# A transformer layer on eight cores: the opening warming call with 7 matmuls in place of 16

## What was changed

The first call of `warm_up`, ahead of the turning of the first tokens, makes 7 matmuls in place of 16. Nothing else differs.

```diff
@@ -769,7 +769,7 @@
                         last.then_inc(out_ready, 1)
 
 
-            warm_up(16)
+            warm_up(7)
             turn_tokens(range(QT))
             pe.wait_ge(silu_ready_c, 1)
             pe.wait_ge(mod_first_loaded, 16)
```

## What the kernel has to compute

```python
mod = (_silu(L0_c) @ L0_wmod).reshape(L0_c.shape[0], 6, 1, -1)
sa, ca, ga, sb, cb, gb = (mod[:, 0], ...)
h = _layernorm(x, axis=-1) * (1 + ca) + sa          # x: (16, 256, 256)
x = x + ga * _L0_attn_ref(h, w_qkv, w_o)            # 16 heads of 128
h = _layernorm(x, axis=-1) * (1 + cb) + sb
x = x + gb * _L0_ffn_ref(h, ...)
```

## The kernel as it stood

| what | value |
|---|---|
| time, median of 2 runs | 247.53 us (247.52 to 247.54) |
| the profiled execution's own time | 248.0 us |
| its span, slowest core (core 1) | 246.2 us |
| spans of all cores | 244.9 to 246.2 us |
| TensorE busy (matmuls) | 239.1 us, 97% of the span |
| TensorE weight loads | 233.7 us, 95% |
| VectorE, ScalarE, GpSimd busy | 71%, 60%, 57% |
| share of TensorE in the chain that ended last | 78% |
| mean granted TensorE clock, cores 0 to 7 | 1.000, except core 1 with 0.998 |

### Profiler output for the unedited kernel

How to read it: one execution, slowest core, us unless ns; L and a number is a source line. 1 busy time by engine, 2 the same in 40 slices (tenths; PEclk the granted TensorE clock), 3 DMA queues, 4 the chain that set the end, 5 groups by cost and what they waited for, 6 DMA issues and landing times.

```text
span 246.2 us, 5347 instructions; the slowest of 8 cores (244.9 to 246.2 us)
## 1 busy us (share of the span) xinstructions
PE 239.1 (97%) x1930; PEld 233.7 (95%) x1930; DVE 174.2 (71%) x391; ACT 148.6 (60%) x396; POOL 141.1 (57%) x153
## 2 busy tenths in 40 slices
PE   7899999999999999999999999999999999999994
PEld 7799999999989999999999999999999999999993
DVE  3656789889777587888987885989565774333393
ACT  2187888888986777686577677636346223223330
POOL 3165698888884655444535429798777834333320
PEclk9999999999999999999999999999999999999999
DMA  6999434355354000220200000232200001000001
GB/s 151 293 289 316 150 108 144 94 170 173 89 138 118 3 1 0 88 85 4 85 3 0 1 3 3 87 108 65 85 3 0 3 0 44 3 0 5 0 0 43
DMA packets 5930, 18.17 MB, mean 74 GB/s; under 512 B 912, under 2 KB 1552, under 8 KB 5776
## 3 DMA queue, kind: packets, MB, share of 16 engines
q1 hardware_dynamic: 5616, 17.77, 23.6%
q10 hardware_dynamic: 288, 0.07, 0.1%
HBM read 17.31 MB, written 0.52 MB: 72 GB/s over the span
## 4 chain that ended last, share of the span: by engine, by line
PE 78%; DVE 9%; ACT 4%; DMA 4%; issue 2%; SPq 0%; DVEq 0%; ACTq 0%
PE ps_s L139 6%; PE ps_s L141 5%; PE ps_s L140 5%; PE ps_o L139 5%; PE ps_o L141 5%; PE ps_o L140 5%; PE ps_k L139 4%; PE ps_q L139 4%; PE ps_q L141 4%; PE ps_q L140 4%; PE ps_k L141 4%; PE ps_k L140 4%; DMA raw_chunk<-heads 4%; PE ps_v L139 3%; PE ps_v L141 3%; PE ps_v L140 3%
## 5 line engine op out<-in xcount | busy, mean ns | idle before, releaser
L1519 POOL TENSOR_TENSOR wsum_lo<-wsum,wsum_hi 128x256 fp32r<-128x256 f32 (+1 forms) x24 | 22.2, 926 | 34.5 <-ACT wsum_hi L939 34.5
L1179 DVE TENSOR_REDUCE negmax<-ps_s 128x2 f32<-128x512 f32 x32 | 21.9, 688 | 13.4 <-PE ps_s L141 13.2
L1510 POOL TENSOR_TENSOR qk_lo<-raw_chunk,qk_hi 128x512 fp32r<-128x512 f32 x16 | 20.7, 1291 | 11.3 <-ACT qk_hi L899 11.3
L1555 POOL TENSOR_TENSOR first_weighted<-glu,weightT 128x256 f32<-128x256 f32 x14 | 10.8, 773 | 25.4 <-DVE glu L1308 25.4
L939 ACT CAST wsum_hi<-wsum 128x256 fp32r<-128x256 f32 (+1 forms) x24 | 11.5, 478 | 21.7 <-DVE wsum L1194 21.7
L922 ACT ACTIVATE probs<-ps_s,negmax 128x256 f32<-128x256 f32 x48 | 22.7, 477 | 2.6 <-DVE negmax L1179 2.6
L1510 POOL TENSOR_TENSOR vo_lo<-raw_chunk,vo_hi 128x512 fp32r<-128x512 f32 x16 | 20.6, 1293 | 4.2 <-ACT vo_hi L899 4.2
L1510 POOL TENSOR_TENSOR late_lo<-raw_chunk,late_hi 128x512 fp32r<-128x512 f32 x14 | 19.3, 1391 | 1.1 <-DVE chosen_by_rank L1273 1.1
L139 PE MATMUL ps_s<-pair_hi 128*128 128x256 f32 x64 | 18.5, 289 | 0.2 <-DVE wsum L1194 0.2
L141 PE MATMUL ps_s<-pair_hi,pair_lo 128*128 128x256 f32 x64 | 18.1, 283 | 0.0
L140 PE MATMUL ps_s<-pair_lo,pair_hi 128*128 128x256 f32 x64 | 18.1, 282 | 0.0
(11 more groups left out here) (342 smaller groups left out, 1013.2 us busy)
## 6 DMA issues: line engine op xcount, KB each, us to landing
raw_chunk<-heads SPq DMA_DIRECT2D x15, 512.0 KB, 5.0
raw_chunk<-ffn SPq DMA_DIRECT2D x12, 512.0 KB, 4.5
mod_rest_sb<-mod_rest SPq DMA_DIRECT2D x1, 1024.0 KB, 10.9
x_sb<-x_tok SPq DMA_DIRECT2D x2, 256.0 KB, 3.4
mod_first_sb<-mod_first SPq DMA_DIRECT2D x1, 512.0 KB, 7.1
raw_chunk<-heads SPq DMA_DIRECT2D x2, 256.0 KB, 8.4
x2T<-x_chan SPq DMA_DIRECT2D x1, 512.0 KB, 13.6
yT<-y_out SPq DMA_DIRECT2D x3, 128.0 KB, 2.3
```

The costliest lines, as they stand in the source:

```text
L1179: nc.vector.tensor_reduce(negmax[:, j * QT:(j + 1) * QT], score_bank(i, j)[:].rearrange("p (q s) -> p q s", q=QT), AX.X, ALU.max, negate=T ...
L1510: nc.gpsimd.tensor_tensor(lo, source, hi.bitcast(F32), ALU.subtract).then_inc(w_lo_ready, 1)
L1519: nc.gpsimd.tensor_tensor(wsum_lo[:, columns(i)], flat[:, columns(i)], wsum_hi[:, columns(i)].bitcast(F32), ALU.subtract).then_inc(wsum_lo ...
L1555: nc.gpsimd.tensor_tensor(target[:], glu[k][:], weightT[b][:, k, :], ALU.mult).then_inc(weighted[k], 1)
```

## A guess before measuring

TensorE was taken to wait early for tokens, weights and DMA, and to be nearly full later. Slow passes (2.2 us) less waits (about 1 and 0.3), plus projections (0.2 to 1): 247.5 + 1.4 = 248.9 us, range 247.5 to 250.4.

## Timing with the edit

Slower: a run takes 0.74% more time than it did.

With seven matmuls the kernel takes 249.56 us (median of 11 runs) against 247.53 us (median of 10). The ratio is 1.0074, 95% interval 1.0059 to 1.0089, so the change costs 1.8 us (1.5 to 2.2). The medians, 2.0 us apart, take in one execution of each kernel that fell into a slower state (264.49 and 266.92 us); the ratio goes by the others alone. The profiled execution took 249.56 us; its slowest core spans 247.8 us, all cores 246.5 to 247.8 us.

A forecast was written before the change was run, and what follows sets the result against it.

The forecast's parts named there:

- Taking matmuls away wins nothing: Opening call: nine matmuls fewer free time nothing can use; transposes some 0.5 us sooner, but modulation still waits for its DMA.
- The seven matmuls end too early: Opening call: at about 0.22 us a slow pass, 14 passes end near 4.8 us, before TensorE speeds up.
- What the slow passes cost: Between 8.90 and 11.6 us: 16 modulation passes, 4 transposes, 2 warming passes, about 0.1 us more each, some 2.2 us.
- waits take up about 1.3 us of it: Around the start of the projections: waits of about 1 us before 12.14 us and 0.3 us behind absorb part.
- projections add 0.2 to 1 us: First projections: speed rises only near 13.7 us, so a few projection matmuls run slowly, adding 0.2 to 1 us.
- nearly all reaches the end: After the projections: TensorE is busy 5.77 of 6 us, so nearly all the delay reaches the end, 248.9 us.
- A price per matmul: Opening call, rival in the experiments: each matmul left out costs 0.2 us, so none at all gives 250.8 us; no chance given.
- only the idle time between the call and the turning of the tokens costs: Before the turning, rival in the experiments: seven matmuls started later recover nearly all, 247.5 to 247.9 us; no chance given.
- Late tokens: Token landing, rival in the experiments: tokens at 7.10 us are the cause, so wider matmuls leave 249.4 us; no chance given.

## Review

### Why the prediction was right, and where two of its steps missed

**Main cause.** The call of seven matmuls ends (5.08 us) before TensorE has sped up to stay. So the passes that lie on the path to the first projections run at the lower speed. On the slowest core these are all 22: 8 of the first modulation product, 4 transposes, 8 of the second product, 2 of the small second warming call. From the start of the first product to the first projections the median core needs 4.56 us in place of 2.44. These 2.12 us are the loss; behind them the median core is some 0.3 us shorter than before. By the ratio of the times, 1.0074 (1.0059 to 1.0089), the cost is 1.8 us: 249.56 us against 247.53. With seven matmuls of twice the columns, which keep TensorE working 4.75 to 6.21 us in place of 3.36, the second modulation product is back at 1.06 us on all cores, and the ratio to the kernel with sixteen is 0.9987 (0.9970 to 1.0003). The Trainium skill, "TensorE: Matmul & The Clock Gate", section "Part 1: The HAM clock gate", says that warming is a matter of time and not of a number of matmuls. The run with the wider matmuls agrees: the same seven, working 4.75 us or more in place of 3.36, lose nothing.

**Taking matmuls away wins nothing: right.** The prediction said that the freed time ends in the wait for the modulation weights. The first product starts at 8.86 us before and 8.90 us after (medians of eight cores); on three cores of the kernel after it was the tokens, not these weights, that came last.

**The seven matmuls end too early: right for six of the eight cores.** The prediction put their end near 4.8 us, at 0.22 us a pass; it was 5.08. On cores 3 and 7 the first turning took 0.67 us in place of the 1.09 us of the others, so there the speed had come, and it was lost again; see the last section.

**What the slow passes cost: right in size.** It was put at 2.2 us for these 22 passes, and 2.12 us were measured.

**That waits take up about 1.3 us of it: wrong.** The prediction took about 1 us for waits ahead of the projections and 0.3 us for waits behind their start, and read this from the slowest core alone. There the first head's weights came late in the kernel before. Their cast began at 11.47 us, and TensorE waited 0.55 us for them before the projections. On the other seven cores nothing was waited for there, since the cast had begun between 9.30 and 10.53 us and the projections at 10.97 to 11.88 us. So this core lost 1.31 us from the first product to the first projections (4.55 us in place of 3.24), the others 1.60 to 2.33. But the late weights did not come again: in the execution profiled after the change the same core's cast began at 9.94 us, and its tokens came late instead. The casts on that core, before and after:

```profile
11.47 0.62 ACT L899 CAST qk_hi<-raw_chunk 128x512 fp32r<-128x512 f32 x1 [6.99 <-DMA raw_chunk<-heads]
...
9.94 0.62 ACT L899 CAST qk_hi<-raw_chunk 128x512 fp32r<-128x512 f32 x1 [4.85 <-DMA raw_chunk<-heads]
```

Which waits made up the 1 us, the prediction does not say. The 0.68 us wait for the modulation weights should be no part of it, as it lies ahead of the slow passes and cannot hide them.

**That projections add 0.2 to 1 us: wrong.** From the first projections to the first scores it was 5.82 us before and 5.76 us after. TensorE had its speed back by then, or within the first two pairs of projections: the first pair takes 0.48 us on four cores and 0.59 to 0.77 us on the others. A slow first pair cost nothing, as a wait for `h_hi` stands behind it: the second pair began 0.69 to 0.70 us after the first where the first was slow, and 0.79 to 0.80 us after it where it took 0.48 us.

The two misses partly cancel. One took 1.3 us off, the other put 0.2 to 1 us on. Without either, the same sum gives 249.7 us; 248.9 us was forecast, and 249.4 us (247.53 times 1.0074) came. That the number came so near is in part luck.

**That nearly all reaches the end: right.** From the first scores the span goes on for 228.1 us before and 227.9 us after.

**What the other explanations would need.** A price per matmul falls: with none at all the kernel took 249.26 us against 247.62, ratio 1.0062 (1.0044 to 1.0080), no more than with seven. That only the idle time between the call and the turning of the tokens costs is not borne out either: with the seven started when the first tokens land, that time was 0.8 us or less on every core, and the kernel still took 248.49 us, ratio 1.0031 (1.0012 to 1.0049). Late tokens fall as well, though the chain of waits of the kernel with seven seems to name them (first 30 us, core 1; start, length, what):

```profile
1.16 5.91 DMA x_sb<-x_tok
7.10 0.75 DVE ln_stats L1116 x2
...
8.73 1.09 PE ps_s L497 x4
9.82 1.71 PE ps_v L488 x8
11.53 0.85 PE ps_o L497 x4
12.38 1.71 PE ps_c L488 x8
```

The chain's longest piece is the DMA of the tokens, but the loss is in the rows below it, on cores with early tokens too. Core 4 turned its first tokens at 6.68 us, earlier than the 8.12 us before, and still began its projections at 13.28 us in place of 11.49. On core 1 itself the first product began 0.71 us later than before (9.61 us in place of 8.90), and that part is the tokens'; the medians of the eight cores are free of it.

### What to carry to other kernels

Warming matmuls are worth what they do to the first dependent chain, and they are to be measured as time: their use is to have TensorE at speed when that chain begins, and a call that stops short of it bought nothing that shows here (none and seven cost the same). Started at 3.5 to 5.2 us in place of 1.72, seven matmuls won back more than half (248.49 us), so where the call ends matters as well as how long it is. To tell whether a wait hides a cost, look at all cores: the slowest one of the profile may have a wait that the others, and its own next execution, lack.

### What the runs showed of the hardware that was not expected

The granted clock is not to be trusted at the start of a trace. On core 1 it reads 1.00, the upper level of 2.4 GHz, while the weight loads take 333 ns in place of 191. Cores 3 and 7 of the kernel with seven matmuls show it fall. On core 3 TensorE turned the first tokens and then began the first product at these times:

```profile
6.58 0.67 PE L497 MATMUL ps_s<-ident,x_sb 128*128 128x128 f32 x4 [1.51 <-DVE x_sb L1123]
...
8.81 1.78 PE L488 MATMUL ps_v<-silu_c,mod_first_sb 128*128 128x128 f32 x8 [1.56 <-DMA mod_first_sb<-mod_first]
```

The same core in stretches (length; then busy time and count of TensorE's matmuls, its weight loads, VectorE, ScalarE, GpSimd; granted clock, DMA share, GB/s):

```profile
6.00:8.00 2.00, 0.67 (x4) 0.40 (x4) 1.74 (x7) 0.00 (x0) 0.79 (x1) 1.00 0.93 216
...
9.00:10.00 1.00, 1.00 (x7) 1.00 (x7) 0.00 (x0) 0.29 (x1) 0.00 (x0) 0.55 1.08 389
10.00:12.00 2.00, 2.00 (x11) 2.00 (x11) 1.23 (x4) 0.33 (x1) 1.27 (x1) 0.50 1.04 354
12.00:12.50 0.50, 0.50 (x4) 0.50 (x4) 0.00 (x0) 0.00 (x0) 0.00 (x0) 0.50 0.83 311
12.50:13.00 0.50, 0.50 (x7) 0.50 (x6) 0.05 (x1) 0.00 (x0) 0.00 (x0) 0.98 1.57 328
```

Here the four transposes from 6.58 us run fast (0.67 us). TensorE had stood idle for 1.51 us before them and stood idle 1.56 us behind them, and about 9 us the granted clock falls to 0.50, the lower level of 1.2 GHz, under the first product (1.78 us). It is back at 1.00 near 12.5 us, after TensorE had worked since 8.81 us. On core 7 it falls just before 9 us, after TensorE had waited 3.03 us for the tokens and turned them in 0.67 us:

```profile
8.00:9.00 1.00, 0.69 (x5) 0.45 (x5) 0.74 (x3) 0.00 (x0) 0.50 (x1) 0.95 1.20 256
9.00:10.00 1.00, 1.00 (x5) 1.00 (x6) 0.55 (x3) 0.00 (x0) 0.00 (x0) 0.50 0.78 250
```

So on two cores of eight the speed did come after the seven matmuls, and it was gone again after the idle time. The other six show 1.00 throughout and the same slow passes: the four transposes of the second turning take 1.06 us on core 3 at a recorded 0.50, and 1.06 us on each of those six at a recorded 1.00. The Trainium skill, "TensorE: Matmul & The Clock Gate", section "Seeing it yourself", warns that single clock events in a trace are not to be fully trusted. These six cores agree, with loads of 333 ns at a recorded 1.00; the lengths of passes and loads are the better witness.

How long TensorE must work before the speed comes differs from core to core. The 32 passes of the kernel before took 5.26 us on core 0 and 6.43 us on core 5, in the same execution:

```profile
1.72 5.26 PE L472 MATMUL ps_q<-ones 128*128 128x128 f32 x32 [1.72 <-POOL ones L1568]
...
1.72 6.43 PE L472 MATMUL ps_q<-ones 128*128 128x128 f32 x32 [1.72 <-POOL ones L1568]
```

With eight cores the unluckiest one sets the time: with the seven started when the first tokens land, two slow cores spanned 246.9 and 247.3 us and the other six 244.4 to 245.5. The margin of a warming call has to cover such cores.
